# Last attention of an eight-stage kernel: exponentials bank by bank, and the last feed-forward's weights split on GpSimd

### Which function is being tuned?

```python
x = _layernorm(x + _L2_ffn_ref(...), axis=-1)
x = _layernorm(x + _L3_attn_ref(...), axis=-1)
x = _layernorm(x + _L3_ffn_ref(...), axis=-1)

def _L3_attn_ref(hidden_states, wq, wk, wv, wo):
    N_HEADS, N_KV, HEAD_DIM = 32, 8, 8
    q, k, v = (hidden_states @ w.T for w in (wq, wk, wv))      # in heads
    q, k = apply_rope(q, cos, sin), apply_rope(k, cos, sin)
    k, v = jnp.repeat(k, 4, axis=2), jnp.repeat(v, 4, axis=2)
    attn = jax.nn.softmax(jnp.einsum('bqhd,bkhd->bhqk', q, k) / sqrt(HEAD_DIM), axis=-1)
    return jnp.einsum('bhqk,bkhd->bqhd', attn, v).reshape(b, s, HIDDEN) @ wo.T

def _L3_ffn_ref(x, lut, gate_idx, up_idx, down_idx):
    h = silu(x @ lut[gate_idx].T) * (x @ lut[up_idx].T)
    return h @ lut[down_idx].T
```

### What was edited?

In the last attention the two matmuls of a pair's transposed scores count up `scoresT_ready` one by one (`PARTS` is 2), and each waits for the exponential that last read its own bank. ACT runs two exponentials of 128x512 in place of one of 128x1024, each behind its own matmul. All other counts on these semaphores are doubled. The causal attention a1 keeps one of each.

The four pieces of f3's weights are now split by GpSimd alone (`SplitWeightsBeside`): for each piece a cast and a subtraction. ACT and DVE have none of it any more. The loads keep their conditions.

```diff
+class SplitWeightsBeside(SplitWeights):
+    def round_hi(self, pool, i):
+        pool.wait_ge(self.loaded[i % self.RING], 16 * (i // self.RING + 1))
+        pool.tensor_copy(self.pieces[i][1], self.raw_of(i)).then_inc(self.hi_done, 1)
+    def rest_lo(self, pool, i):
+        pool.wait_ge(self.hi_done, i + 1)
+        pool.tensor_tensor(self.pieces[i][2], self.raw_of(i), f32(self.pieces[i][1]), ALU.subtract).then_inc(self.lo_done, 1)
+    def scalar(self, act, slot, slots):
+        pass
+    def vector(self, dve, slot, slots):
+        pass
+    def gpsimd(self, pool, slot, slots):
+        for i in self.due(slot, slots):
+            self.round_hi(pool, i)
+            self.rest_lo(pool, i)
...
+    PARTS = 2 if SHARED_KEYS else 1
...
-            if p < PAIRS_ALONE:
-                wait(pe, probs_ready, 1, p, 0)
-            else:
-                pe.wait_ge(probs_ready, p - 1)
+            before = p - 1 if p < PAIRS_ALONE else p - 2
...
                 for t in range(TILES):
-                    last = pe.matmul(home[:, t].rearrange("p (b q) -> p b q", b=2), alone(s, kv_block(b), j)[:, t * P:(t + 1) * P],
-                                     qT[:, s, b:b + 2], start=True, stop=not causal, skip_group_check=True)
+                    wait(pe, probs_ready, TILES, before, t + 1)
+                    pe.matmul(home[:, t].rearrange("p (b q) -> p b q", b=2), alone(s, kv_block(b), j)[:, t * P:(t + 1) * P],
+                              qT[:, s, b:b + 2], start=True, stop=True, skip_group_check=True).then_inc(scoresT_ready, 1)
+                return
...
-            pe.wait_ge(probs_ready, 2 * n + 2)
+            pe.wait_ge(probs_ready, PARTS * (2 * n + 2))
...
-            act.wait_ge(scoresT_ready, p + 1)
             if p >= PROB_PAIRS:
 
                 act.wait_ge(values_done, (p - PROB_PAIRS) // 2 + 1)
-            nc.scalar.activation(probs[:, p % PROB_PAIRS], home_T(p)[:, :, 0:WIDTH], ACT.Exp, scale=scale).then_inc(probs_ready, 1)
+            for part in range(PARTS):
+                act.wait_ge(scoresT_ready, PARTS * p + part + 1)
+                of = slice(part, part + 1) if PARTS == 2 else slice(0, 2)
+                nc.scalar.activation(probs[:, p % PROB_PAIRS, of], home_T(p)[:, of, 0:WIDTH], ACT.Exp, scale=scale).then_inc(probs_ready, 1)
...
-        f3_split = SplitWeights(nc, a3_mem, "f3_split", f3_pieces, after=finished(5), raw=own_shared.take(2, half * looked_up["act"].shape[2]))
+        f3_split = SplitWeightsBeside(nc, a3_mem, "f3_split", f3_pieces, after=finished(5), raw=own_shared.take(2, half * looked_up["act"].shape[2]))
```

More of the change, by code:

```diff
@@ L1439, in scoresT @@
                 for t in range(TILES):
-                    last = pe.matmul(home[:, t].rearrange("p (b q) -> p b q", b=2), alone(s, kv_block(b), j)[:, t * P:(t + 1) * P],
-                                     qT[:, s, b:b + 2], start=True, stop=not causal, skip_group_check=True)
+                    wait(pe, probs_ready, TILES, before, t + 1)
+                    pe.matmul(home[:, t].rearrange("p (b q) -> p b q", b=2), alone(s, kv_block(b), j)[:, t * P:(t + 1) * P],
+                              qT[:, s, b:b + 2], start=True, stop=True, skip_group_check=True).then_inc(scoresT_ready, 1)
+                return
             else:
+                wait(pe, probs_ready, 1, before, 1)
                 for t, (at, start, end) in enumerate(spans_T):
@@ L1541, in turn @@
             if K_TURNS * s + i >= K_RING:
-                act.wait_ge(scoresT_ready, PER_GROUP * (K_TURNS * s + i + 1 - K_RING))
+                act.wait_ge(scoresT_ready, PARTS * PER_GROUP * (K_TURNS * s + i + 1 - K_RING))
             for j in range(0, PER_BLOCK, 2):
@@ L1608, in turn @@
             if K_TURNS * s + i >= K_RING:
-                dve.wait_ge(scoresT_ready, PER_GROUP * (K_TURNS * s + i + 1 - K_RING))
+                dve.wait_ge(scoresT_ready, PARTS * PER_GROUP * (K_TURNS * s + i + 1 - K_RING))
             for j in range(1, PER_BLOCK, 2):
@@ L1697, in gpsimd @@
         return {"set_pads": set_pads, "clear": clear_others, "sides": sum_rotated, "out": measure, "beside": besides}
-    leaves = {0: (oT_lo, 1), 1: (norm.z_ready, first_n + 1), 2: (max_ready, PAIRS) if causal else (probs_ready, PAIRS), 3: (o_ready, OUTPUTS) if causal else (probs_ready, PAIRS),
-              4: (probs_ready, PAIRS), 5: (probs_ready, PAIRS), 6: (oT_lo, 2), 7: (norm.z_ready, first_n + 2)}
+    all_probs = (probs_ready, PARTS * PAIRS)
+    leaves = {0: (oT_lo, 1), 1: (norm.z_ready, first_n + 1), 2: (max_ready, PAIRS) if causal else all_probs, 3: (o_ready, OUTPUTS) if causal else all_probs,
+              4: all_probs, 5: all_probs, 6: (oT_lo, 2), 7: (norm.z_ready, first_n + 2)}
     return Stage(schedule, sync, tensor, scalar, vector, gpsimd, leaves)
```

### What does the profiler show before the change?

The page is one execution under the profiler, slowest core; times in us unless marked ns, Lnnn a source line. Parts: engine busy times, 40 slices in busy tenths (PEclk is TensorE's granted clock), DMA queues, the critical chain, the costliest instruction groups (busy, mean ns, idle before and its releaser), DMA issues.

```text
span 586.0 us, 9259 instructions; the slowest of 8 cores (577.8 to 586.0 us)
## 1 busy us (share of the span) xinstructions
PE 486.3 (83%) x3426; PEld 416.5 (71%) x3426; DVE 424.7 (72%) x777; ACT 300.3 (51%) x541; POOL 177.6 (30%) x167
## 2 busy tenths in 40 slices
PE   2887999889999988797777769798598778998894
PEld 1787999789879976565577658786587654555793
DVE  3585988888548877999557887589856776764544
ACT  2473666456546846798568611020234357667531
POOL 0122121696303481443233259056002310000101
PEclk9998999989999997899896868799698799999997
DMA  8557331000001130231021111010000100200001
GB/s 206 184 156 268 105 85 51 3 27 10 19 1 53 51 100 1 64 100 64 0 69 52 51 48 28 0 56 27 1 23 23 55 4 24 82 1 0 1 1 37
DMA packets 12428, 31.23 MB, mean 53 GB/s; under 512 B 2400, under 2 KB 4832, under 8 KB 12000
## 3 DMA queue, kind: packets, MB, share of 16 engines
q1 hardware_dynamic: 10560, 25.27, 14.5%
q0 software_dynamic: 1536, 4.72, 2.2%
q10 hardware_dynamic: 288, 0.66, 0.5%
HBM read 27.75 MB, written 2.88 MB: 52 GB/s over the span
## 4 chain that ended last, share of the span: by engine, by line
PE 48%; DVE 26%; ACT 10%; issue 9%; DMA 3%; POOL 2%; DVEq 0%; POOLq 0%; ACTq 0%
PE banks L867 6%; PE banks L2355 4%; DVE all_lut_buffers L581 4%; PE banks L885 3%; PE banks L2386 3%; PE banks L2272 3%; PE banks L2333 3%; ACT a_probs L1553 3%; PE banks L1468 3%; PE banks L1875 2%; PE banks L1852 2%; PE banks L1416 2%; PE banks L1440 2%; PE banks L1389 2%; DVE a_q_pad L1634 2%
## 5 line engine op out<-in xcount | busy, mean ns | idle before, releaser
L602 POOL TENSOR_SCALAR all_lut_bit<-all_lut_buffers 128x384 uint8<-128x384 bf16 (+1 forms) x36 | 43.8, 1218 | 118.3 <-DVE all_lut_buffers L581 77.6
L559 ACT ACTIVATE all_lut_buffers<-all_lut_low_bit,all_lut,all_lut_steps 128x384 f32<-128x384 bf16 x96 | 66.5, 704 | 12.7 <-DVE all_lut_buffers L581 12.6
L581 DVE COPY_PREDICATED all_lut_buffers<-all_lut_bit,all_lut_buffers 128x384 f32<-128x384 uint8 x84 | 58.6, 698 | 1.2
L727 POOL TENSOR_TENSOR all_rstd<-all_mean_var,all_eps 128x2 f32<-128x2 f32 x16 | 3.1, 195 | 186.1 <-DVE all_mean_var L717 181.2
L1553 ACT ACTIVATE a_probs<-banks 128x1024 f32<-128x1024 f32 (+1 forms) x48 | 45.8, 956 | 16.0 <-PE banks L1440 12.6
L867 PE MATMUL banks<-all_xT,f_act 128*128 128x256 f32 x280 | 47.3, 302 | 1.8 <-DVE all_xT L777 1.8
L1636 DVE TENSOR_REDUCE a_q_pad<-banks 128x4 f32<-128x1024 f32 x32 | 38.5, 1220 | 12.9 <-PE banks L1416 12.7
L867 PE MATMUL banks<-all_xT,f_mul 128*128 128x256 f32 x280 | 45.0, 294 | 0.0
L885 PE MATMUL banks<-f_down,f_h 128*128 128x256 f32 (+2 forms) x184 | 32.4, 307 | 13.5 <-DVE f_h L939 13.5
L867 PEld LDWEIGHTS banks<-all_xT,f_act 128*128 128x128 f32 x280 | 40.4, 204 | 3.1 <-DVE all_xT L777 2.9
L1416 PE MATMUL banks<-a_kT,a_qT 128*128 128x512 f32 x96 | 36.0, 448 | 4.9 <-DVE a_q_pad L1634 4.4
(11 more groups left out here) (228 smaller groups left out, 1249.2 us busy)
## 6 DMA issues: line engine op xcount, KB each, us to landing
all_shared<-in_a_q SPq DMA_DIRECT2D x4, 512.0 KB, 11.6
a__26112_54<-in_a_out SPq DMA_DIRECT2D x3, 512.0 KB, 12.9
all_shared<-in_f_act SPq DMA_DIRECT2D x1, 1024.0 KB, 7.6
all_shared<-in_f_mul SPq DMA_DIRECT2D x1, 1024.0 KB, 9.7
all_shared<-in_f_down SPq DMA_DIRECT2D x1, 1024.0 KB, 13.0
a__26112_54<-in_f_act SPq DMA_DIRECT2D x2, 512.0 KB, 7.4
a__26112_54<-in_f_mul SPq DMA_DIRECT2D x2, 512.0 KB, 6.3
a__26112_54<-in_f_down SPq DMA_DIRECT2D x2, 512.0 KB, 4.3
```

The costliest lines, as they stand in the source:

```text
L559: self.nc.scalar.activation(self.leaf(c, v), self.low_bit[:, c % 2], ACT.Identity, scale=self.steps[:, v:v + 1], bias=self.lut[:, 2 * v:2 ...
L581: dve.copy_predicated(to, self.bit[:, c % 2, 3 - bit], of).then_inc(self.merged, 1)
L602: pool.tensor_scalar(to, of, self.THRESHOLDS[k], None, ALU.is_ge).then_inc(self.compared, 1)
```

### What were the times without the change?

| | before |
|---|---|
| median of 2 runs | 588.12 us (587.6 to 588.64) |
| the profiled execution, its time | 587.75 us |
| its span on the slowest core (the profile is of this core) | 586.0 us |
| spans of the cores | 577.8 to 586.0 us |
| PE, DVE, ACT, POOL busy | 486.3, 424.7, 300.3, 177.6 us |

### Faster or slower?

The kernel needs nearly the same time, 0.44% less.

| | before | changed |
|---|---|---|
| median, same chip | 587.87 us | 585.28 us |
| ratio to before | 1 | 0.9956, 95% interval 0.9935 to 0.9977 |
| the profiled execution | 587.75 us | 587.37 us |
| its spans on the cores | 577.8 to 586.0 us | 574.9 to 585.6 us |

So 2.6 us were gained (1.4 to 3.8), within 2% of before. The time lies in the range over all cases, 584.0 to 589.0 us, but outside the likeliest case's own, 586.7 to 587.8, which had forecast a gain of only 0.5.

A forecast was written before the change was run, and what follows sets the result against it. It took the last attention's loop of transposed scores and exponentials as the bound: 2.6 us gained without the opening, 2.1 lost there, so 0.5 off 587.75 gives 587.2 us; range 586.7 to 587.8, all cases 584.0 to 589.0.

The forecast's parts named there:

- the likeliest case: Last attention: DVE held up by POOL and PE at the lower clock; 587.2 us, range 586.7 to 587.8, chance 0.50.
- Halves of the exponential: Last attention's loop: 1.10 us a pair; 0.30 us gained in six first half rounds, 0.1 in five second ones.
- the tail: End of the last attention, where PE waits for its last pairs: 0.3 us gained.
- The opening's 0.87: Last attention, first exponential to first V: exponentials by bank bring the first V 0.87 us earlier.
- The casts cost nothing before: Last attention: ACT's four casts were hidden by the wait for exponentials, so taking them away is worth 0.
- Had they stayed they would cost up to 0.4 us a round: Last attention: exponentials by bank take the casts' cover away; left on ACT they cost up to 0.4 us a round.
- POOL holds DVE up, one instruction ahead of each difference: Opening of the last attention: POOL's splits delay DVE's last two differences, so R of pair 4 starts 2.3 us late.
- PE stands idle for 2.3 us: Opening, ahead of the scores of pair 6: PE idles, then runs at 1.2 GHz for 3.2 to 5.7 us.
- predicted loss of 2.1: Opening: first V 2.1 us later, taken between 1.55 and 2.65 for short and long spells at the lower clock.
- the 0.55 us: Opening: lateness of the first V from the delay even at the full clock, 481.7 against 481.14.
- DVE waits, but the clock stays up: Rival for the opening: DVE held up at PE's full clock, 2.05 us gained in all, 585.7 us; chance 0.20.
- DVE is not held up: Rival for the opening: DVE is served before POOL, all of the loop's gain counts, 584.2 us; chance 0.12.

The follow-up runs named there:

- e1: Kernel before with the exponentials by bank alone, the four pieces still split on ACT and DVE: 0.9988 of before; first V at 8.97 us.
- e3: Changed kernel, but POOL begins its splits only when DVE's last difference is done: 0.9974 of before; first V at 8.97 us.
- e2: Kernel before with the four pieces split on POOL alone, one exponential still for two banks: 1.0021 of before.
- e5: Changed kernel with POOL behind DVE's last difference and six matmuls filling PE's idle time behind the second sequence's key turn: 0.9934 of before.
- e6: Kernel before with exponentials by bank, splits still on ACT and DVE, and six matmuls filling PE's idle time behind the key turn: 0.9919 of before.
- e8: Changed kernel with POOL behind DVE's last difference, which DVE repeats five times so PE idles 2.33 us in the opening: one core of eight fell; traces only.
- e11: Changed kernel with POOL behind DVE's last difference and two added matmuls between the first V's wait and V: 3 of 8 cores fell; traces only.
- e4: Changed kernel with seven matmuls filling PE's idle time ahead of the scores of pair 6: 0.9972 of before; no core fell.

### Why the prediction came out as it did

- **Halves of the exponential: right, the second halves a little undersized.** 1.10 us a pair was taken, 1.08 to 1.10 measured. First half rounds: 0.30 taken for each of six; five gave 0.33 to 0.36 (3.98 to 3.62 above) and the one behind the key turn 0.05 to 0.08, so 1.8 in all, as predicted. Second: 0.1 taken, 0.12 to 0.22 measured. With the tail, 2.6 us were predicted between the first and the last V, and it was 63.6 less 60.8, 2.8. The opening's 0.87 was 0.82 (e1, e3).
- **The casts cost nothing before: right** (e2). **"Had they stayed they would cost up to 0.4 us a round": wrong.** They cost 0.25 us in all, in one round (e5, e6).
- **POOL holds DVE up, one instruction ahead of each difference: right in the mechanism, the delay mis-sized**: 2.3 us predicted, 1.75 measured. The subtraction took 1.85 us and not 2.0, and the held L1650 ended only 0.09 us behind it, where its whole 0.23 had been added; L1651 ended 0.28 behind the cast, not 0.42. The second cast did not wait for L1650 either: it starts at 475.43, and L1650 ends at 475.59. The cast, 0.82 us, was 0.08 dearer than assumed. (The bound of 2.1 us for casts of 2.0 comes to 2.6 by the prediction's own rule; nothing else hangs on it.) The Trainium skill (GPSIMD Engine Reference, Elementwise — side-by-side cycle accounting, and Engine selection) gave estimates of 1.7 and 0.64 us, under both measurements, but its delay near 1.7 is closer to the measured one than 2.3, which came from rows of other forms. (With the lower clock priced as in the prediction's own sum, that delay gives 586.6 us, not the 586 written beside it.) The Trainium skill (SBUF — State Buffer, Who interferes with whom) has this rule: a DVE instruction with two SBUF inputs and a GpSimd instruction that reads SBUF shut each other out, the second to issue waits, and a reduction is never touched. The rows agree: L1650 started 0.60 us behind POOL's subtraction and L1651 0.08 behind its cast, both waited, and R, with its input in PSUM (the memory that matmuls write to), kept its 1.2 us beside POOL's next subtraction (476.48, two in 2.34 us).
- **"PE stands idle for 2.3 us" and so the lower clock: the step that failed.** It was read off two idle times, 2.05 and 1.47 us, each with a fall behind it, as if their length decided, and on all cores alike. The same trace has idle times of that size with no fall (shown below). With the predicted idle time itself (e8) one core of eight fell. With the real one 2 and 3 of eight did (1 in e2), and the clock cost them 0.8 to 1.65 us. Of the predicted loss of 2.1 the clock's own part was 1.55, so its price on a core that falls was near (a pair of S took 0.73 us at 2.4 GHz and 1.22 at 1.2, where 0.5 and 0.95 had been taken); that every core falls was not. On the rest the first V was where it had been before (9.80 and 9.78): the delay of E, 0.83 us, ate the loop's 0.82, and the 0.55 us that the prediction had put there besides the clock came to nothing.
- **The sum.** On most cores it reads 2.8 + 0 in place of 2.6 - 2.1. That is the rival "DVE waits, but the clock stays up", a gain of 2.05 us predicted where 2.6 was measured (1.4 to 3.8); its own opening term was too dear by 0.55, for the delay. Of the slowest core alone, the profile looks like the forecast, but the time is a median over executions, and the cores that fall differ from one to the next. That the time lies in the range of all cases is owed to the range's width, not to the case that was held most likely.
- **The rival "DVE is not held up" had the wrong time too.** It was given a gain of 3.5 us; e3 is that case, and its mean span fell by 1.9. The opening's gain was paid back at the key turn, at a stall that the change doesn't touch and that no step of the prediction had looked at.

The idle times without a fall, on core 1 of the kernel before, the core of the earlier trace rows; the granted clock is 1.00 in the 2 us behind each:

```profile
269.26 0.38 PE L1416 MATMUL banks<-a_kT,a_qT 128*128 128x256 f32 x1 [1.71 <-DVE a_q_pad L1634]
...
324.61 0.74 PE L885 MATMUL banks<-f_down,f_h 128*128 128x256 f32 x4 [1.95 <-DVE f_h L939]
...
494.64 0.63 PE L1389 MATMUL banks<-all_ident,a_q_pad 128*128 128x128 f32 x4 [1.53 <-ACT a_kT L1544]
```

### What carries over to other kernels?

Take the two halves of a change apart before crediting either: here one alone was hardly faster, one alone was slower, and together they kept the gain only through a shift in time that neither was made for. Before an idle time of PE is charged with the lower clock, look in the same trace for idle times as long that had none. A stall of PE had two prices here, its length and the clock behind it, and the second went by where the stall lay, so a change that moves a stall by a microsecond can gain or lose more than it was worth itself; a few matmuls into a free bank, with no one waiting for them, took that price away (e5, e6: 0.992 to 0.993 of before, the splits on either engine). Work put on POOL without a wait starts at once: look for DVE instructions with two operands in SBUF right behind its start.

### What did the hardware show that was not expected?

Idle time of PE of one length, 1.53 us, in one place of the program took 31 cores of 32 to 1.2 GHz, 0.5 us later 3 of 8, and 0.8 to 1.0 us later 0 of 27. A longer one, 2.33 us, which ended 6.6 us behind the same sum, took down 1 of 8 (e8).

Which cores fall is not mere chance. Every core had been at the lower level once shortly before, from some 12 us ahead of the last rotated sum in most. Of the 32 cores with the idle time in the opening (changed twice, e2, e8), seven fell: six in which that earlier stretch began 11.4 to 11.7 us ahead of the sum, and one with 9.6. Of the 25 that kept their clock it was 11.7 to 12.2 in 24 and 8.5 in one. In e11 the three that fell had 11.4 to 11.6, the five others 11.8 to 12.1. So a fall goes with how far that earlier stretch lies back as well as with the place in the program; no run moved that stretch, so it is a pattern and not a shown cause. Only one of e4's eight cores (11.65 us) lay where cores fell, so e4 shows little, and what shows idle time to be a cause is e5 and e6. What the chip counts is not shown by these rows, nor why three cores fell twice.
